# A loop over pairs of tiles on TensorE, written out as straight-line code, in a one-core recommender tower

### What is the reference?

```python
e = jnp.stack([tbl_f[ids[:, f]] for f in range(26)], axis=1)        # (1024, 26, 32)
x1 = jnp.einsum('bik,bjk,hij->bhk', e, e, W1) + b1                    # h = 128
x2 = jnp.einsum('bik,bjk,hij->bhk', x1, e, W2) + b2
z = jnp.sum(jnp.concatenate([x1, x2], axis=1), axis=-1)               # (1024, 256)
h = jnp.concatenate([z, dense_ctx], axis=1)                           # (1024, 272)
h = jnp.maximum(h @ W_top1 + b_top1, 0.0)                             # 512
h = jnp.maximum(h @ W_top2 + b_top2, 0.0)                             # 256
y = h @ W_top3
```

### Which lines change?

TensorE's loop is replaced by a Python loop, so that its five steady steps stand one behind another in the program, with constants in the waits and in the address of `densT`. A semaphore that TensorE raised at each span of a cube, and that nobody waits on, goes too. The loops of ScalarE, VectorE, GpSimd and SyncE stay.

```diff
-        spans_begun = sem("spans_begun")
...
                     if i % SPAN == 0:
                         if not (begin and u < 4):
                             pe.wait_ge(c_out, emptied_before(t, u) if u == 0 else emptied_before(t, u + 1))
-                        pe.sem_inc(spans_begun, 1)
...
-            with pe.Fori(0, NPAIR - 2) as n:
-                for s in range(2):
-                    steady(2 * n + s + 1, s)
-            steady(NT - 3, 0)
+            for t in range(1, NT - 2):
+                steady(t, (t + 1) % 2)
```

### What does the profiler show before the change?

How to read it: one execution, slowest core, us unless ns; L and a number is a source line. 1 busy time by engine, 2 the same in 40 slices (tenths; PEclk the granted TensorE clock), 3 DMA queues, 4 the chain that set the end, 5 groups by cost and what they waited for, 6 DMA issues and landing times.

```text
span 287.0 us, 10491 instructions
## 1 busy us (share of the span) xinstructions
PE 258.2 (90%) x4425; PEld 217.0 (76%) x4425; DVE 165.0 (57%) x680; ACT 152.3 (53%) x347; POOL 170.4 (59%) x174
## 2 busy tenths in 40 slices
PE   1999999843899599999995899999999999996897
PEld 0344444743899599899894898998899898996795
DVE  3999799899999993719370965545473810000000
ACT  8345689873516943537552345466447442176203
POOL 5777777777777777777777777777777100000000
PEclk9999999995999955999999559999999999998599
DMA  5991010041300440016114401053144024004100
GB/s 144 316 302 20 11 16 11 16 105 34 84 14 16 105 106 15 16 23 158 41 16 106 107 11 18 14 126 82 16 103 107 7 52 129 2 15 117 55 2 1
DMA packets 29332, 18.94 MB, mean 66 GB/s; under 512 B 4180, under 2 KB 27589, under 8 KB 29286
## 3 DMA queue, kind: packets, MB, share of 16 engines
q1 hardware_dynamic: 23910, 15.50, 19.7%
q0 software_dynamic: 5376, 2.76, 6.2%
HBM read 13.13 MB, written 5.12 MB: 64 GB/s over the span
## 4 chain that ended last, share of the span: by engine, by line
PE 82%; ACT 7%; issue 7%; DVE 2%; DMA 1%; SPq 0%; ACTq 0%; DVEq 0%
PE pC L725 26%; PE pZ L733 22%; PE pC L686 8%; PE pX L737 5%; PE pZ L737 4%; ACT CS_ODD L585 4%; PE pY L788 4%; PE pX L788 3%; PE pZ L702 3%; PE pY L733 2%; PE pY L702 2%; PE pX L702 1%; ACT arena L562 1%; DVE P L411 1%; PE pY L798 1%
## 5 line engine op out<-in xcount | busy, mean ns | idle before, releaser
L384 POOL DMA_INDIRECT E<-in_tbl,ids_now x126 | 126.3, 1003 | 38.4 <-issue 38.1
L585 ACT COPY CS_EVEN<-pC 74x288 f32<-74x288 f32 (+1 forms) x64 | 44.8, 815 | 33.1 <-PE pC L725 33.1
L725 PE MATMUL pC<-BD,P 64*64 64x54 f32 (+1 forms) x1536 | 45.2, 243 | 10.9 <-issue 8.2
L725 PEld LDWEIGHTS pC<-BD,P 64*64 64x64 f32 (+1 forms) x1536 | 42.9, 159 | 14.1 <-issue 12.8
L384 POOL DMA_INDIRECT E<-in_tbl,ids_all x42 | 43.4, 1033 | 14.5 <-issue 12.5
L585 ACT COPY CS_ODD<-pC 74x288 f32<-74x288 f32 (+1 forms) x64 | 43.5, 813 | 14.5 <-PE pC L725 14.0
L725 PE MATMUL pC<-BD,arena 64*64 64x54 f32 (+1 forms) x1536 | 37.2, 227 | 3.4 <-issue 2.4
L725 PEld LDWEIGHTS pC<-BD,arena 64*64 64x64 f32 (+1 forms) x1536 | 34.8, 140 | 5.7 <-issue 4.0
L506 DVE TENSOR_TENSOR arena<-arena 128x32 f32<-128x32 f32 (+6 forms) x104 | 33.3, 392 | 0.1
L506 DVE TENSOR_TENSOR P<-XT 128x32 f32<-128x32 f32 (+6 forms) x104 | 33.2, 389 | 0.1
L733 PE MATMUL pZ<-CS_ODD,arena 128*128 128x128 f32 x208 | 29.4, 300 | 0.0
(11 more groups left out here) (84 smaller groups left out, 313.0 us busy)
## 6 DMA issues: line engine op xcount, KB each, us to landing
arena<-packed SPq DMA_DIRECT2D x8, 448.0 KB
packed<-CS_EVEN SPq DMA_DIRECT2D x4, 510.0 KB
packed<-CS_ODD SPq DMA_DIRECT2D x4, 510.0 KB
E<-in_tbl,ids_now POOLq DMA_INDIRECT x126, 2.4
CS_EVEN<-in_hot_ids SPq DMA_DIRECT2D x5, 256.0 KB, 5.2
W2T<-in_cw SPq DMA_DIRECT2D x4, 320.0 KB, 5.9
A<-in_w_top SPq DMA_DIRECT2D x2, 512.0 KB
E<-in_tbl,ids_all POOLq DMA_INDIRECT x42, 2.4
```

Of the source, the lines that this page charges most:

```text
L384: nc.gpsimd.indirect_dma_start(out=E[:, s, f - HOT, :], out_offset=None, in_=tables[f], in_offset=bass.IndirectOffsetOnAxis(ap=i.bitcast(U ...
L585: nc.scalar.copy(by_sample[:, j % 2, SPAN * (j // 2):SPAN * (j // 2 + 1)], c_bank(u)[0:rows, 0:2 * SPAN * n_l].rearrange("p (i q l) -> p i ...
L725: mm = nc.tensor.matmul(c_bank(u + r)[64 * half:64 * half + c1 - c0, at_i:at_i + 2 * n_l].rearrange("p (q l) -> p q l", l=n_l), P[s][rows, ...
```

### What were the times without the change?

| | |
|---|---|
| time, median of 3 runs | 290.88 us (287.01 to 295.99) |
| the profiled execution's own time | 288.87 us |
| its span in the profile | 287.0 us |
| PE busy | 258.2 us (90%), 4425 matmuls |
| weight load (PEld) busy | 217.0 us (76%) |
| GpSimd, VectorE, ScalarE busy | 170.4, 165.0, 152.3 us |
| PE's share of the chain that ended last | 82% |
| mean granted TensorE clock | 0.923 of full speed |

### What was predicted before the run?

TensorE was taken to bound the steady steps. The pause of 4.09 us plus step 3's clock loss (30.11 - 24.15) made 10.05 us; 290.88 less that is 280.8 us, stated as 280.5, range 276 to 286.

### Did it help?

The edit saved 5.1% of the run time.

| | before | after |
|---|---|---|
| time, median of 10 runs each | 291.78 us (286.84 to 297.05) | 275.35 us (273.64 to 363.57) |
| ratio, with its 95% interval | | 0.9492 [0.9424, 0.9561] |
| the profiled execution's own time | 288.87 us | 274.02 us |
| its span | 287.0 us | 272.2 us |
| mean granted TensorE clock | 0.923 | 0.956 |

The kernel is 5.1% faster. (Disturbed runs, like the one of 363.57 us, are left out of the ratio.) On the page of the kernel after, the clock row has lost two of its dents: the one in slices 23 and 24 and the one near the end. The one around slice 15 is still there.

A forecast was written before the change was run, and what follows sets the result against it.

The forecast's parts named there:

- the hole: Where TensorE's loop turns back, between steps 2 and 3: 4.09 us without a matmul, put down to branch and code fetch.
- repack's transfers: Repack's DMA also runs at seams 1 to 2, 3 to 4 and 4 to 5, which show no such hole.
- a second price in clock: Step 3, behind the turn of the loop: clock 0.78 and 30.11 us, against 24.15 us for step 4 at 1.00.
- its wait of 1.84 us for ScalarE: Start of step 1: TensorE waits 1.84 us for ScalarE; this wait and the low clock stay after the change.
- the dropped raises and the registers: Semaphore raises and register values on TensorE: stood behind matmuls already running back to back, so credited with no gain.
- a microsecond or two from VectorE: Tiles 5 and 6 wanted 10 us sooner while gathers keep pace: VectorE might take back a microsecond or two.
- The strongest way to miss: TensorE lacks code under repack's load; hole and low clock return at a straight-line seam: nothing gained, about 290 us.
- Sum: 4.09 + (30.11 - 24.15) = 10.05 us: Turn of the loop and step 3: pause plus lost clock, 10.05 us gained, all on the path setting the end.

### Why was the prediction right about the loop, and 5 us short in all?

The main cause of the measured outcome (291.78 to 275.35 us, ratio 0.9492 [0.9424, 0.9561]) is the taken branch of TensorE's loop, which the change took out. At it, TensorE waited 4.09 us for code between the second and the third of its five steady steps, and ran most of the next step at a low granted clock: 30.11 us at a mean of 0.78, where that step takes 23.94 us at 1.00 without the hole. Steps 2 to 5 gained 10.45 us. A second cause, which the forecast didn't have, gave 5.15 us in the tail, the stretch from the last tile's first cube to the end: a wait for code in the middle of a cube moved to a place where it costs nothing.

- The forecast put the hole down to the branch and the fetch behind it. Right: with the loop begun one step later, the hole (4.13 us) and the slow step (29.78 us) moved to the seam between steps 3 and 4, and the time stayed, 292.07 us in one run. The Trainium skill, "Runtime: NRT & Kernel Launch", section "Instruction fetch mechanics", says that a taken branch to code outside the blocks at hand makes the engine wait for a fetch; the trace agrees, with 4.09 us, in which one block of code is fetched.
- It held that repack's transfers played no part, as other seams had them without a hole. Half right: they make no hole, but they lengthen this one. With most of them left out the hole was 2.35 us. With them, the DMA engines were 84% busy for the 1.36 us between the last matmul and the start of the code's transfer.
- It gave the hole a second price in clock, 5.96 us, all on the path that sets the end. Right: step 3 gained 6.17 us (30.11 - 23.94). Even the hole of 2.35 us left that step at 29.04 us.
- It left step 1 slow, behind its wait of 1.84 us for ScalarE. Right: 30.15 us after, 30.24 before.
- It gave the dropped raises and the registers nothing. Right for the raises: with the loop written out and the raises kept, steps 2 to 4 took 23.90, 23.91 and 23.88 us. The registers weren't tried apart from the branch, but inside a step nothing is seen of them: step 2, in the loop, took 23.92 us and step 5, behind it, 23.91.
- It feared a microsecond or two from VectorE. Nothing came in the profile after, where no wait of TensorE in the steady steps is for VectorE. The risk is real all the same: in one execution of the written-out kernel with 26 small matmuls ahead, TensorE waited 3.69 us for VectorE, which waited for gathered rows.
- The strongest way to miss that it named was that TensorE runs out of code under repack's load and does so again in the straight line. In the steady steps it doesn't. But the mechanism is real, and was at work elsewhere in the kernel before.
- **The step that failed** is "Sum: 4.09 + (30.11 - 24.15) = 10.05 us", which holds the rest of the kernel fixed. The spans differ by 14.8 us. The missing term is the tail, from the last tile's first cube to the end: 35.55 us before, 30.40 after. In the last cube, which runs 512 instructions of TensorE with no other work mixed in, the code runs out at a boundary between blocks of 256 instructions. In the kernel before that came 54 matmuls before the cube's end (as the profile counts them, two for each of the source), with a hole of 1.76 us, and then the clock fell and 52 matmuls took 8.76 us instead of 6.00. Writing out the loop moved the boundary to 2 matmuls before the end, where ScalarE's evictions, 6.10 us without a break, cover the hole of 0.99 us. Eight kernels bear it out: with the boundary at 54, tails of 33.5 to 35.6 us; at 2, 30.4 to 32.0, with or without the loop. Moving the code of the kernel after back by 104 instructions with small matmuls at the start brought the tail back to 35.37 us, at a ratio to the kernel before of 0.9697 [0.9549, 0.9845] in place of 0.9492. Moving that of the kernel before by 152 instructions, loop kept, brought its tail to 30.58 us; its time stayed (0.9954 [0.9882, 1.0027]), as the move began the steps 3.20 us later and gave the turn of the loop a second hole.

The hole of 1.76 us stood in the chain of waits of the kernel before; I looked for holes only in the stretch with the branch. Where it would go took a count of instructions in both compiled programs, but an edit that moves code by some hundred instructions shifts such holes, and the range of 276 to 286 us should have allowed for that: the median of 275.35 us lies just below it, and the 290.88 us that the forecast started from, times the ratio of 0.9492, is 276.1, its lower edge.

What stays open: what sets the moment at which a code transfer begins, on which, with its length, the length of a hole hangs (0.99 to 1.41 us at 2 matmuls, 1.31 to 1.76 at 54), and how much clock each costs (the written-out kernel with the raises kept has a tail of 32.03 us at a clock of 0.94, the kernel after 30.40 at 1.00). How far the 5 us is luck of this one layout is open as well: only two places of the boundary were tried.

### What carries over to other kernels?

Read the seam of a hardware loop on the busiest engine by itself: if there is a hole of a few microseconds put down to issue, a written-out body can win it back, and on TensorE also the clock behind it, here 1.5 times the hole. Look through the whole trace for further issue holes in stretches that run matmuls of some 17 ns each without a break; here they sat at multiples of 256 instructions, and any edit ahead of them moves them. When such a hole falls where another engine is what the chain waits for, it is free, so two layouts of the same work can differ by 5 us.

### What did the runs show of the hardware?

- A semaphore raise as an instruction of its own takes TensorE 0.154 us when many stand in a row: 104 more of them began the first matmul 16.01 us later (32.85 - 16.84). Eight in a steady step of 24 us cost nothing that can be seen.
- Straight-line code isn't free of fetch holes. In the last cube, 256 instructions (128 counted matmuls with their loads) take 2.09 us, and the boundary shows; the cubes of tiles 0 and 1, which have no other work mixed in either, have such holes too, of 0.76, 3.32 and 0.61 us before and 2.93 and 1.07 after; in the steady steps, about 1,010 instructions in 23.9 us, none does. The Trainium skill, same section as above, calls the cost of crossing a block boundary mostly hidden; here that holds at some 6 us a block and not at 2.09.
- A block of code is there late: in the last cubes of the eight kernels, matmuls resumed 2.25 to 2.87 us after its transfer began, of which the transfer took 0.93 to 1.42. Behind the taken branch it was 2.73 to 2.83 us in four kernels.
- The pause at a taken branch was 2.35 us with a DMA share of 0.10 and 4.09 us with 0.40, the difference lying ahead of the transfer. When only four counted matmuls stood between the loop's start and a block boundary, a second hole of 2.36 us followed the first of 4.18.
- After a hole of 2.35 us, with a mean granted clock of 1.00 in the hole itself, the next cube took 7.97 us against 4.46: the low level of the two, 1.2 GHz, can come after the pause is over.
